# An audio tower on one core: column-split mixing products, fewer bias and zero products, an earlier shift, and half banks seeded with the maxima

**Profile.** How to read it: one execution, slowest core, us unless ns; L and a number is a source line. 1 busy time by engine, 2 the same in 40 slices (tenths; PEclk the granted TensorE clock), 3 DMA queues, 4 the chain that set the end, 5 groups by cost and what they waited for, 6 DMA issues and landing times.

```text
span 1595.4 us, 30310 instructions
## 1 busy us (share of the span) xinstructions
PE 1506.3 (94%) x11596; PEld 1014.9 (64%) x11596; DVE 1062.1 (67%) x2085; ACT 723.5 (45%) x1272; POOL 576.5 (36%) x632
## 2 busy tenths in 40 slices
PE   2889998999999799999999999999999999999998
PEld 2456765766666577777777777778885444444444
DVE  5855445565566567677868786855557875876766
ACT  2231122212121255565555565556666665465555
POOL 2220001000110567703370237001995664555655
PEclk9899999999999899999999999999999999999999
DMA  7431110110000368712360325000233442344443
GB/s 209 97 116 30 23 29 22 31 34 21 15 27 27 69 137 171 182 19 62 61 160 6 62 61 130 10 19 2 74 97 103 120 142 89 119 139 126 143 128 109
DMA packets 143773, 128.43 MB, mean 81 GB/s; under 512 B 86837, under 2 KB 124173, under 8 KB 142605
## 3 DMA queue, kind: packets, MB, share of 16 engines
q1 hardware_dynamic: 127053, 110.62, 27.2%
q0 software_dynamic: 2272, 12.06, 2.5%
q10 hardware_dynamic: 14304, 3.81, 1.1%
HBM read 106.21 MB, written 5.28 MB: 70 GB/s over the span
## 4 chain that ended last, share of the span: by engine, by line
PE 80%; DVE 11%; ACT 3%; DMA 3%; POOL 2%; issue 2%; SPq 0%; DVEq 0%; POOLq 0%; ACTq 0%
PE ps L1723 5%; PE ps L1725 5%; PE ps L1724 5%; PE ps L1928 4%; PE ps L2001 4%; PE ps L2002 4%; PE ps L2003 4%; PE ps L1922 4%; PE ps L1923 4%; PE ps L1896 4%; PE ps L1885 4%; PE ps L1891 4%; PE ps L1886 4%; PE ps L1861 3%; PE ps L2013 2%; PE ps L2015 2%
## 5 line engine op out<-in xcount | busy, mean ns | idle before, releaser
L989 ACT ACTIVATE region_c<-ps 128x720 f16<-128x720 f32 (+1 forms) x228 | 175.6, 770 | 258.2 <-PE ps L1896 258.1
L857 POOL TENSOR_TENSOR region_k<-region_c,region_k 128x480 f16<-128x480 f32 x198 | 217.0, 1098 | 170.7 <-ACT region_k L1110 170.6
L1359 DVE TENSOR_TENSOR region_c<-ps,region_c 128x720 f16<-128x720 f32 (+1 forms) x228 | 206.1, 904 | 95.4 <-ACT ps L990 93.1
L1723 PE MATMUL ps<-region_k 128*128 128x360 f16 (+1 forms) x752 | 241.2, 321 | 5.5 <-DVE region_k L1183 4.3
L1725 PE MATMUL ps<-region_k 128*128 128x360 f16 (+1 forms) x752 | 240.8, 320 | 0.0
L1724 PE MATMUL ps<-region_k 128*128 128x360 f16 (+1 forms) x752 | 240.6, 320 | 0.0
L1364 DVE TENSOR_REDUCE region_c<-ps 120x1 f32<-120x512 f32 x252 | 173.6, 689 | 85.9 <-PE ps L1861 83.5
L1922 PE MATMUL ps<-region_k,region_c 128*120 128x129 f16 (+1 forms) x1368 | 180.8, 221 | 0.0
L1923 PE MATMUL ps<-region_k,region_c 128*120 128x128 f16 (+1 forms) x1368 | 180.0, 220 | 0.0
L990 ACT ACTIVATE ps<-ps 128x720 f32<-128x720 f32 (+1 forms) x228 | 174.4, 765 | 0.0
L741 POOL TENSOR_TENSOR vare<-mv,eps 120x6 f32<-120x6 f32 x20 | 4.0, 199 | 464.9 <-DVE mv L1262 464.9
(11 more groups left out here) (277 smaller groups left out, 2821.1 us busy)
## 6 DMA issues: line engine op xcount, KB each, us to landing
gates<-gates_dram SPq DMA_DIRECT2D x384, 120.0 KB, 2.8
region_c<-in_k SPq DMA_DIRECT2D x56, 256.0 KB, 2.9
region_c<-in_v SPq DMA_DIRECT2D x56, 256.0 KB, 3.1
region_c<-in_WcT POOLq DMA_DIRECT2D x8, 1024.0 KB, 7.0
region_c<-in_experts SPq DMA_DIRECT2D x18, 352.0 KB, 3.1
gates<-band_dram SPq DMA_DIRECT2D x26, 189.0 KB
region_c<-in_k POOLq DMA_DIRECT2D x14, 256.0 KB, 3.0
region_k<-region_c SPq DMA_TRANSPOSE x120, 3.1
```

What stands on the lines that cost most here:

```text
L857: g.tensor_tensor(a_lo[u], ac[u], a_hi[u], ALU.subtract).then_inc(s["a_lo_ready"], 1)
L1359: v.tensor_tensor(halves(p_lo[u][0:parts]), two(2 * u, parts), halves(p_hi[u][0:parts]), ALU.subtract).then_inc(s["lo_ready"], 1)
L1723: mm(o, wh[:, m, j], xh[:, j:j + w], start=(j == 0), stop=False)
```

**Old kernel.**

| what | before |
|---|---|
| median of 3 runs | 1594.2 us (1593.02 to 1594.37) |
| profiled execution, its own time | 1597.26 us |
| its span | 1595.4 us |
| granted TensorE clock, mean share of full | 0.983 |
| PE busy | 1506.3 us, 94% |
| DVE busy | 1062.1 us, 67% |
| ACT busy | 723.5 us, 45% |
| POOL busy | 576.5 us, 36% |
| chain that ended last | PE 80%, DVE 11%, ACT 3%, DMA 3%, POOL 2% |

**Task.**

```python
# x: (4, 750, 128). Layer 0: token mixing, causal attention; layer 1: cross attention, experts
logits = (x @ Wl.T + bl).reshape(B, T, 4, 31)             # 31 taps, 4 heads of 32 channels
w = softmax(where(valid, logits, -inf))
y = einsum('bthk,btkhd->bthd', w, xg) + bias              # xg: the 31 neighbours of each t
z = selu(conv(y, Wc) + bc) @ W2.T + b2                    # 720 positions are left
...                                                       # causal self-attention, layer norm
scores = einsum('bqd,bkd->bqk', qh, kh) / temperature     # 720 queries, 7200 keys, 4 batches
out = einsum('bqk,bkd->bqd', softmax(scores), vh) @ fc_w.T + residual
out = layernorm(out)
router_logits = einsum('bsd,ed->bse', x, router_w) + bias # 64 experts, the top 6 are used
...                                                       # gated experts, two shared ones
```

**Patch.**

- The product that applies the mixing weights, one of 126x128 by 384 columns, becomes four, one for each head, of 126x32 by 96 columns, each writing its own 32 partitions; VectorE adds the token bias in one operation instead of four.
- The products that set the value sums to zero and close them are gone: the first value product starts the bank, and the waits for the closing product become waits for the last value product.
- The router bias is added by VectorE, not by a product.
- The first batch's shift is computed one step earlier, before the end of the last convolution product; the down projection of the last batch moves behind the first two key tiles.
- In every second key tile (even t from 2), the second half bank is written by ScalarE with the maxima before the scores are accumulated on it, and its fourth product is gone; in the last batch VectorE does so with the first half of the odd tiles from 5. The maxima are first spread over the partitions with one product for each half, and copied to SBUF.
- A tile's products go half by half.

```diff
-        steps.append((QUARTERS - 1, (MAX, 0, "shift", 0)))
+        steps.append((QUARTERS - 2, (MAX, 0, "shift", 0)))
...
+        def seeded(b, t, w):
+            return (t % 2 == 0 and 2 <= t < KT) if w else (b + 1 == B and t % 2 == 1 and FIRST_ODD <= t < KT)
...
                 a.activation(st, st, ACT.Exp).then_inc(s["exp_sum"], 1)
+                if t == 0:
+                    spread_shift(b, 1)
+                if t == 1 and b + 1 == B:
+                    spread_shift(b, 0)
+                if seeded(b, t + 1, 1):
+                    seed(b, t + 1, 1 - u)
...
+            def seed(b, t, u):
+                if t == 2:
+                    act.wait_ge(s["shift_sb"], b + 1)
+                act.wait_ge(s["lo_ready"], TILES * b + t - 1)
+                a.activation(bank(2 * u + 1)[:, 0:HALF], shiftb[1], ACT.Copy).then_inc(s["seed_act"], 1)
...
-                for r in range(R):
-                    last = v.tensor_scalar((shift[b % 2] if b else shift0)[:, r, :], ident[0:P, 0:P], nm[:, r:r + 1],
-                                           None, ALU.mult)
-                last.then_inc(s["shift_ready"], 1)
+                v.tensor_tensor(shift[b % 2] if b else shift0[:], ident[0:P, 0:P].unsqueeze(1).broadcast_to((P, R, P)),
+                                nm[:].unsqueeze(2).broadcast_to((P, R, P)), ALU.mult).then_inc(s["shift_ready"], 1)
...
+                if seeded(b, t + 2, 0):
+                    if t + 2 == FIRST_ODD:
+                        dve.wait_ge(s["shift_sb"], B + 1)
+                    dve.wait_ge(s["lo_ready"], TILES * b + t + 1)
+                    v.tensor_copy(bank(2 * u)[:, 0:HALF], shiftb[0]).then_inc(s["seed_dve"], 1)
...
-                    last = mm(bank(bk)[:, 0:HEADS * WT], xw[band_buffer(b, k)[0]], bandT[k % 2 * (b == 0)], start=True, stop=True)
+                    x, w = xw[band_buffer(b, k)[0]], bandT[k % 2 * (b == 0)]
+                    for g in range(HEADS):
+                        rows32 = slice(32 * g, 32 * g + 32)
+                        last = mm(ps[rows32, bk, 0:WT], x[:, rows32], w[:, g * WT:(g + 1) * WT], start=True, stop=True)
...
-                        mm(o, xnT[:, r * P:(r + 1) * P], rw_sb[:], start=True, stop=False)
-                        last = mm(o, ones[0:1, 0:P], rb_sb[:], start=False, stop=True)
+                        last = mm(o, xnT[:, r * P:(r + 1) * P], rw_sb[:], start=True, stop=True)
...
+                def high(w):
+                    q = slice(w * HALF, (w + 1) * HALF)
+                    o = bank(2 * u + w, parts)[:, 0:HALF]
+                    if seeded(b, t, w):
+                        pe.wait_ge(*((s["seed_act"], act_seeds(b, t)) if w else (s["seed_dve"], dve_seeds(t))))
+                    mm(o, kh, q_hi[:, b, q], start=not seeded(b, t, w), stop=False, skip_group_check=True)
+                    mm(o, kh, q_lo[:, b, q], start=False, stop=False, skip_group_check=True)
...
+                a, z = (1, 0) if seeded(b, t, 0) else (0, 1)
+                high(a)
+                low(a)
+                subtract(a)
                 if row is not None:
                     maximum_of(b + 1, *row)
+                high(z)
+                last = low(z)
+                if not seeded(b, t, z):
+                    last = subtract(z)
+                last.then_inc(s["st_ps"], 1)
...
-                    mm(sums(r), ph, vh, start=False, stop=False, skip_group_check=True)
+                    mm(sums(r), ph, vh, start=t == 0 and r % 3 == 0, stop=False, skip_group_check=True)
...
-            def zero_sums(start):
-                for w in range(2):
-                    last = mm(bank(6 + w, P)[:, 0:3 * (C + 1)], ones16[0:1, 0:P], zrow[:, 0:3 * (C + 1)],
-                              start=start, stop=not start, skip_group_check=True)
-                return last
...
                 key_scores(b, 0, 0)
-                if b:
-                    pe.wait_ge(s["acc_free"], 2 * b)
-                zero_sums(True)
                 if b == 0:
                     pe.wait_ge(s["first_free"], R * NCH + 1)
-                    for k in range(2):
-                        down(B - 1, k)
...
+                spread_shift(b, 1)
...
+                        if i == t == 0:
+                            pe.wait_ge(s["shift_sb"], b + 1)
+                            if b + 1 < B:
+                                prepare_tail(b + 1)
+                                maximum_of(b + 1, *first)
+                            else:
+                                spread_shift(b, 0)
...
+                        if b == i == 0 and t < 2:
+                            down(B - 1, t)
...
-                zero_sums(False).then_inc(s["acc_ps"], 1)
```

More of the change, by code:

```diff
@@ L157, in shared_turns @@
                 continue
-            bank = 3
+            bank = 5 if kind == DOWN and at == B - 1 else 3
             if kind == MIX and at == 0:
@@ L205 @@
              ("act", "query", 1, 1, 13), ("dve", "query", 1, 1, 14)]
-SOLO_STEPS = ([("dve", "stats", 0, 0), ("dve", "stats", 1, 1), ("dve", "stats", 2, 1), ("act", "norm", 0, 4),
+SOLO_STEPS = ([("dve", "stats", 0, 1), ("dve", "stats", 1, 2), ("dve", "stats", 2, 2), ("act", "norm", 0, 4),
                ("act", "norm", 1, 5)]
@@ L304, in take @@
         return piece
+FIRST_ODD = 5
 def tower(nc, d, out):
@@ L331, in tower @@
         rows = sb("rows", [P, 6, C])
+        shiftb = (w2_sb[:].rearrange("p m c -> p (m c)")[:, 0:HALF], sb("shift_b", [128, HALF], F16)[:])
         rw_sb = sb("rw_sb", [128, E])
-        rb_sb = sb("rb_sb", [1, E])
+        rb_sb = sb("rb_sb", [P, E])
         g0 = sb("g0", [128, 128])
@@ L500, in tower @@
             post_full post_free k16_in k16_ready first_ps first_free klo_ready v_split mx_ps mx_free shift_ready
-            st_ps p_hi_ready exp_sum lo_ready pv_done acc_ps acc_free rden_ready wf_done
+            shift_ps shift_sb seed_act seed_dve st_ps p_hi_ready exp_sum lo_ready pv_done acc_free rden_ready wf_done
             shifted_logits logits_exp msk_ready gates_ready gate_turned gates_out
@@ L522, in two, with act_seeds, dve_seeds @@
             return ps[0:parts, n:n + 2, 0:HALF]
+        def act_seeds(b, t):
+            return (KT // 2 - 1) * b + t // 2
+        def dve_seeds(t):
+            return (t - FIRST_ODD) // 2 + 1
+        def seeded(b, t, w):
+            return (t % 2 == 0 and 2 <= t < KT) if w else (b + 1 == B and t % 2 == 1 and FIRST_ODD <= t < KT)
         def halves(ap):
@@ L562, in tower @@
             (w1_sb, "W1"), (fc_sb, "fcT"), (bc_sb, "bc"), (w2_sb, "W2T"), (causal, "causal"),
-            (before, "before"), (rw_sb, "rwT"), (rb_sb, "rb"),
+            (before, "before"), (rw_sb, "rwT"),
         ]
@@ L566, in tower @@
         MIX_IN = 16 * (len(mix_loads) + 1)
-        CONST_IN = 16 * (len(const_loads) + len(row_loads))
+        CONST_IN = 16 * (len(const_loads) + len(row_loads) + 1)
         block = ctx.enter_context(nc.Block())
@@ L601, in _ @@
                         sp.dma_start(dst[:], d[name]).then_inc(s["const_in"], 16)
+                    sp.dma_start(rb_sb[:], d["rb"].rearrange("a e -> (a e)").partition_broadcast(P)).then_inc(s["const_in"], 16)
                     for n, name in enumerate(row_loads):
@@ L663, in _ @@
             sp.wait_ge(s["klo_ready"], 2 + CHUNKS * B)
-            sp.wait_ge(s["acc_ps"], B - 1)
+            sp.wait_ge(s["pv_done"], TILES * (B - 1))
             for n in range(3 * NWP):
@@ L786, in split_tail @@
                 if b >= 2:
-                    pool.wait_ge(s["acc_ps"], b - 1)
+                    pool.wait_ge(s["pv_done"], TILES * (b - 1))
                 pool.wait_ge(s_tail, 32 * (b + 1))
@@ L844, in _ @@
                 power_of_variance(3 * B + 2 * (B - 2) + n + 1)
-            pool.wait_ge(s["acc_ps"], B - 1)
+            pool.wait_ge(s["pv_done"], TILES * (B - 1))
             for n in range(3 * NWP):
@@ L990, in exponentials, with spread_shift @@
                 a.activation(st, st, ACT.Exp).then_inc(s["exp_sum"], 1)
+                if t == 0:
[4 more added lines that the diff above has]
+                    seed(b, t + 1, 1 - u)
+            def spread_shift(b, w):
+                act.wait_ge(s["shift_ps"], b + 2 - w)
+                if w == 1 and b:
+                    act.wait_ge(s["seed_act"], act_seeds(b, 0))
+                a.activation(shiftb[w], bank(4)[:, 0:HALF], ACT.Copy
+                             ).then_inc(s["shift_sb"], 1)
+            def seed(b, t, u):
[3 more added lines that the diff above has]
+                a.activation(bank(2 * u + 1)[:, 0:HALF], shiftb[1], ACT.Copy).then_inc(s["seed_act"], 1)
             def step(kind, b, what, k):
@@ L1167, in mix @@
                     dve.wait_ge(s["shared_full"], turn)
[L1168 to L1172, removed]
+                    own.link(v.tensor_scalar(ytmp[:, k * WT:(k + 1) * WT], bank(bk)[:, 0:WT], tokb[:], None, ALU.add))
                     dve.sem_inc(s["dve_read"], 1)
@@ L1460, in post @@
```

(63 more changed lines are left out.)

**After the run.** The kernel now needs 1.8% less time.

The changed kernel took 1566.2 us (median of 4 runs, 1563.11 to 1567.24) against 1594.28 us before: a ratio of 0.9822, with a 95% interval of 0.9805 to 0.9839. That is 28 us less (1.8%, clear of the spread of the runs), where 21 were forecast.

The account below looks back on a forecast made before the run. The prediction took TensorE to bound the kernel almost everywhere. Its terms, 8.3 + 2.5 + 1.9 + 2 + 4.8 + 6 - 2, gave about 23 us, of which 21 were taken: 1573 us, range 1561 to 1586.

Parts of the forecast that it names:

- mixing step: Mixing product as four column products: some 0.3 us gained if they overlap, as much lost if not, 32 times; 2 us taken.
- bias products: Router logits on TensorE: 24 bias products of about 0.34 us each go, about 8.3 us gained.
- The shift: Start of the key stage: computing it before the last convolution product finishes removes TensorE's single wait of 4.8 us.
- The seeds: Key tiles: 108 ScalarE and 26 VectorE seeds remove products, 20 us gross; 6 us net, less 2 for spreading the shifts.
- The zero products: Value sums: sixteen products of 0.15 us each go, 2.5 us, plus 1.9 us they waited for the sums to be read.

**Why the prediction was right, and where its terms were off.**

The forecast was 1573 us, in a range of 1561 to 1586; the kernel took 1566.2 us, 28 less than before. **The main cause is that two of the changes were worth more than TensorE's own time in them: the mixing step, with four column products and one addition on VectorE in place of four (19 us), and the logits without bias products (13 us).** With the whole mixing product and the four additions put back, the kernel took 1585.3 us, with the four additions alone 1579.0 us, with the bias products alone 1579.4 us, against 1566.2. By the ratios to before, measured on each chip, these are 18, 16 and 15 us, each to within some 4 or 5, so which of the two changes was worth more is not settled. The shift comes next.

- **The mixing step.** The forecast asked whether the four column products overlap, and took 2 us. They overlap: the four hold TensorE 0.40 us where the whole product held it 0.65, and 24 of them beside the convolution give 6 us by these figures. The Trainium skill says in "TensorEngine Tiling (Array Packing)", section Tiling Modes, that different tiles can load weights and multiply in parallel; the trace agrees, though 0.65 to 0.40 is far from a quarter. The failed step is to have counted only TensorE, and VectorE's additions at nothing. The four took 1.31 us, the one takes 0.32, and where VectorE comes last in the convolution stage TensorE waits for it: 2.53 us before against 1.77 after in one such place, and 4.9 us more over the stage with the four additions put back. Behind the 2.53 us the granted clock fell to 0.50; but a wait of 2.76 us elsewhere was followed by no fall and one of 1.99 us by one, so that the shorter waits saved falls of the clock is not shown. The convolution stage went from 494.9 to 482.3 us; it took 498.2 with the whole step put back and 490.5 with the additions alone.
- **The bias products** of the router's logits. Forecast 8.3 us, from 24 products of 0.34 us. With them put back the kernel took 1579.4 us, 13 us more. The mechanism was right, the term too small: they stretched the run of small products, in which or just behind which the granted clock fell to 0.50, in all four batches with them and in none without. Logits products then took 0.59 us instead of 0.34, and score products behind them started 0.30 instead of 0.15 us apart.
- **The shift**, the first batch's negated maxima, computed a step earlier. Forecast 4.8 us, one wait. With the shift at its old place the kernel took 1573.7 us, 7.5 us more, with a wait of 3.05 us (the shift being one operation now), then a clock of 0.50 behind it. Again the wait alone was counted and not what follows it. One trace, of the fastest execution, shows 3.8 of the 7.5 us in the key stage; the rest is in no trace.
- **The seeds**, half banks written with the maxima so that a product goes. Forecast 6 us net, less 2 for spreading the maxima. Without any seeding the kernel took 1566.0 us, the same to within some 4 us: the net is nothing that can be told from zero. The forecast had the mechanism, the seed that comes late behind two exponentials, and sized what it gives back too small: 14 of the 20 us of products saved, and 2 for spreading the maxima, where all 20 went. TensorE's weight loads waited 36.9 us for seeds in 71 times (part of this is covered by the product before), and the copies of the spread maxima cost 3.3 us of waits. With the seed put ahead of the exponentials the waits for seeds fell to 2.8 us and the kernel took 1558.0 us, 8 us less. Of the 20 us 8 are then paid out; TensorE then waits 10.4 us for VectorE's low part of the weights, where it waited 1.8.
- **The zero products** of the value sums. Forecast 2.5 us, and 1.9 us of waits. They were not tried alone, so what they gave is not shown. In the changed kernel TensorE waits 3.3 us at the batches' starts for the copies of the spread maxima, which belong to the seeds.

That the total fell into the range is luck in part: the mixing step was taken at 2 us and measured 19, the bias products and the shift were taken too low, the seeds too high, and the range was 25 us wide.

The terms undone one by one, 19, 13, 7.5 and 0, add up to 40 us, more than the 28 measured. The first three may each hold falls of the clock, and these differ between executions: in the kernel without seeds the convolution stage, where nothing differs, was 3.9 us longer. How the 28 us divide exactly stays open; so does what shortened the experts' stage by 4.9 us, of which the bias products explain 2.1 (six of 0.35 us) by themselves, and 3.4 by that stage's length with them put back (394.4 against 391.0 us).

**What to carry to other kernels.**

- Price a wait of TensorE by the products behind it too: in this kernel runs of twelve small fp32 products brought microseconds at half the clock in all eight places, runs of six in none of four, and waits did (of 1.99, 2.53 and 3.05 us) in some places but not in others (1.77 and 2.76 us).
- When an operation is reshaped, count the engines that read its result as well: four heads in the same columns and their own partitions let VectorE do in 0.32 us what took 1.31.
- Ask where work moved to an engine with time to spare will stand in that engine's own chain: in this kernel the seed behind two exponentials paid nothing, ahead of them 8 us.

**What the runs showed of the hardware.**

- An addition on VectorE took the same time for a quarter of the partitions: 32 partitions by 96 columns took 314 ns, 128 by 96 took 319 ns (medians).
- A product of one row in fp32 (1x64 columns) holds TensorE as long as one of 128 rows: both 0.35 us.
- The granted clock fell to its lower level, 1.2 of 2.4 GHz, not only behind waits but in or just behind an unbroken run of twelve small fp32 products, in which TensorE counted as busy all the time: in all four batches before the change, in all four with the bias products put back, and behind none of the four runs of six in the changed kernel. The Trainium skill puts the fall down to idle stretches and says that the gate follows how busy the array has been ("TensorE: Matmul & The Clock Gate", Part 1); the trace shows a fall without any idle stretch in its records.
